# Four buffers instead of two for an expert layer's gathered rows, and loops over four tiles on every engine

## What was changed

`XG` gets four buffers, with four gather semaphores, used in turn. In the turn of tile t GpSimd issues the gather of tile t+5, after the transpose and the gate copy of tile t+1 as before; five gathers are issued ahead of the loop instead of three. The gather and scatter semaphores are now shared by the two experts stages, with an offset for the second. ScalarE, VectorE and GpSimd get loops over four tiles, as TensorE has. The scatters keep their two buffers and their order.

```diff
-        IDC = sb("IDC", 4, i32)
+        IDC = sb("IDC", 6, i32)
...
-        XG = ftake(2 * XW).rearrange("p (b n) -> p b n", b=2)
+        AHEAD = 4
+        XG = ftake(AHEAD * XW).rearrange("p (b n) -> p b n", b=AHEAD)
...
-        R = [{**ROUTE, **{n: sem(f"{n}_{f}") for n in ("gath0", "gath1", "scat0", "scat1")}} for f in range(2)]
+        ROWS = {n: sem(f"route_{n}") for n in ("gath0", "gath1", "gath2", "gath3", "scat0", "scat1")}
+        R = [{**ROUTE, **ROWS}, {**ROUTE, **ROWS}]
...
-            gath, scat = (r["gath0"], r["gath1"]), (r["scat0"], r["scat1"])
+            gath, scat = [r[f"gath{b}"] for b in range(AHEAD)], (r["scat0"], r["scat1"])
+            gathered = [16 * f * len(range(b, SLOTS_T, AHEAD)) for b in range(AHEAD)]
+            scattered = [16 * f * len(range(b, SLOTS_T, 2)) for b in range(2)]
...
-            def gather(t, p):
-                need(eng, r["tr"], t - 1)
-                need(eng, r["gate"], t - 1)
+            def gather(t, b):
+                need(eng, r["tr"], t - AHEAD + 1)
+                need(eng, r["gate"], t - AHEAD + 1)
                 eng.wait_ge(r["idx"], 1)
-                st(eng.tensor_copy(IDC[:, p:p + 1], IDX[:, ds(t, 1)]))
+                st(eng.tensor_copy(IDC[:, b:b + 1], IDX[:, ds(t, 1)]))
                 st.after()
-                eng.indirect_dma_start(out=XG[:, p, :], out_offset=None, in_=xn_dram,
...
+                eng.indirect_dma_start(out=XG[:, b, :], out_offset=None, in_=xn_dram,
...
-            def pe_transpose(t, h, p):
+            def pe_transpose(t, turn, b):
                 need(eng, r["xt"], t)
-                eng.wait_ge(gath[p], 16 * (h + 1))
+                eng.wait_ge(gath[b], 16 * (turn + 1) + gathered[b])
...
-                        if there(t + 3):
-                            gather(t + 3, o)
+                        if there(t + AHEAD + 1):
+                            gather(t + AHEAD + 1, (2 * odd + p + 1) % AHEAD)
                         scatter(t, h, p)
                         st.clear()
...
-                for t in range(3):
-                    gather(t, t % 2)
+                for t in range(AHEAD + 1):
+                    gather(t, t % AHEAD)
...
-            looped = SLOTS_T // 2 - (2 if eng_name == "pe" else 1 + 6 * splits)
+            looped = SLOTS_T // 2 - 2 - 6 * splits
             body(0)
-            if eng_name == "pe":
-                with eng.Fori(0, (looped - 1) // 2) as g:
-                    body(2 * g + 1, odd=1)
-                    body(2 * g + 2, odd=0)
-            else:
-                with eng.Fori(1, looped) as h:
-                    body(h, odd=0)
+            with eng.Fori(0, (looped - 1) // 2) as g:
+                body(2 * g + 1, odd=1, turn=g)
+                body(2 * g + 2, odd=0, turn=g + 1)
```

More of the change, by code:

```diff
@@ L679, in slot @@
                 return eng.snap(register, min_val=0, max_val=1)
-            def gather(t, p):
-                need(eng, r["tr"], t - 1)
-                need(eng, r["gate"], t - 1)
+            def gather(t, b):
+                need(eng, r["tr"], t - AHEAD + 1)
+                need(eng, r["gate"], t - AHEAD + 1)
                 eng.wait_ge(r["idx"], 1)
-                st(eng.tensor_copy(IDC[:, p:p + 1], IDX[:, ds(t, 1)]))
+                st(eng.tensor_copy(IDC[:, b:b + 1], IDX[:, ds(t, 1)]))
                 st.after()
-                eng.indirect_dma_start(out=XG[:, p, :], out_offset=None, in_=xn_dram,
-                                       in_offset=bass.IndirectOffsetOnAxis(ap=IDC[:, p:p + 1], axis=0)
-                                       ).then_inc(gath[p], 16)
+                eng.indirect_dma_start(out=XG[:, b, :], out_offset=None, in_=xn_dram,
+                                       in_offset=bass.IndirectOffsetOnAxis(ap=IDC[:, b:b + 1], axis=0)
+                                       ).then_inc(gath[b], 16)
             def scatter(t, h, p):
@@ L693, in scatter @@
                 if not (isinstance(t, int) and t == 0):
-                    eng.wait_ge(scat[1 - p], 16 * (h + p))
-                st(eng.tensor_copy(IDC[:, 2 + p:3 + p], IDX[:, ds(t, 1)]))
+                    eng.wait_ge(scat[1 - p], 16 * (h + p) + scattered[1 - p])
+                st(eng.tensor_copy(IDC[:, AHEAD + p:AHEAD + p + 1], IDX[:, ds(t, 1)]))
                 st.after()
-                eng.indirect_dma_start(out=acc, out_offset=bass.IndirectOffsetOnAxis(ap=IDC[:, 2 + p:3 + p], axis=0),
+                eng.indirect_dma_start(out=acc, out_offset=bass.IndirectOffsetOnAxis(ap=IDC[:, AHEAD + p:AHEAD + p + 1], axis=0),
                                        in_=YO[:, p, :], in_offset=None, compute_op=ALU.add
                                        ).then_inc(scat[p], 16)
-            def pe_transpose(t, h, p):
+            def pe_transpose(t, turn, b):
                 need(eng, r["xt"], t)
-                eng.wait_ge(gath[p], 16 * (h + 1))
+                eng.wait_ge(gath[b], 16 * (turn + 1) + gathered[b])
                 for k in range(KD):
-                    i = eng.transpose(BK[4][:, k * P:(k + 1) * P], XG[:, p, k * P:(k + 1) * P], ident)
+                    i = eng.transpose(BK[4][:, k * P:(k + 1) * P], XG[:, b, k * P:(k + 1) * P], ident)
                 i.then_inc(r["tr"], 1)
@@ L770, in dve_xt, with dve_hidden @@
                 eng.tensor_tensor(XFL[:, p], BK[4][:, 0:D], XFH[:, p].bitcast(f32), ALU.subtract).then_inc(r["xt"], 1)
-            def dve_hidden(t, p, rest):
+            def dve_hidden(t, p, rest, b):
                 take_expert(p)
@@ L776, in dve_hidden @@
                 need(eng, r["yo"], t - 1)
-                eng.tensor_copy(GATE[:, p:p + 1], XG[:, p, D:XW][:, ds(e, 1)]).then_inc(r["gate"], 1)
+                eng.tensor_copy(GATE[:, p:p + 1], XG[:, b, D:XW][:, ds(e, 1)]).then_inc(r["gate"], 1)
                 need(eng, r["gated"], t - 1)
@@ L798, in dve_out @@
                 e = expert(p)
-                need(eng, scat[p], 16 * h)
+                need(eng, scat[p], 16 * h + scattered[p])
                 eng.wait_ge(r["y"], t + 1)
@@ L805, in there, with body @@
                 return not isinstance(x, int) or x < SLOTS_T
-            def body(h, parts=(0, 1), odd=None):
-                odd = h % 2 if odd is None else odd
+            def body(h, parts=(0, 1), odd=None, turn=None):
+                odd, turn = (h % 2, h // 2) if odd is None else (odd, turn)
                 for p in parts:
@@ L822, in body @@
                         if there(t + 2):
-                            pe_transpose(t + 2, h + 1, p)
+                            pe_transpose(t + 2, turn + odd, at)
                         if there(t + 1):
@@ L841, in body @@
                         if there(t + 1):
-                            dve_hidden(t + 1, o, t)
+                            dve_hidden(t + 1, o, t, (2 * odd + p + 1) % AHEAD)
                         else:
@@ L870, in experts @@
                 dve_xt(1, 1)
-                dve_hidden(0, 0, None)
+                dve_hidden(0, 0, None, 0)
             def weight_part(n):
@@ L899, in experts @@
             if eng_name == "pool":
-                eng.wait_ge(scat[0], 16 * (SLOTS_T // 2 + 1))
-                eng.wait_ge(scat[1], 16 * (SLOTS_T // 2))
+                eng.wait_ge(scat[0], 16 * (SLOTS_T // 2 + 1) + scattered[0])
+                eng.wait_ge(scat[1], 16 * (SLOTS_T // 2) + scattered[1])
         block = ctx.enter_context(nc.Block())
```

## What the kernel has to compute

```python
def _L0_ffn_ref(x, Wr, br, Wl1, bl1, Wl2, bl2, biases_N):
    D, H, N, K = (256, 512, 8, 2)
    ...
    scores_BSN = jnp.einsum('bsd,nd->bsn', x, Wr) + br
    w_BSN = jax.nn.softmax(scores_BSN, axis=-1)
    _, idx_BSK = jax.lax.top_k(scores_BSN + biases_N[None, None, :], K)
    ...
    h_NM2H = jnp.einsum('md,ndh->nmh', x_MD, Wl1) + bl1[:, None, :]
    a_NMH, b_NMH = (h_NM2H[..., :H], h_NM2H[..., H:])
    y_NMD = jnp.einsum('nmh,nhd->nmd', jax.nn.silu(a_NMH) * b_NMH, Wl2) + bl2[:, None, :]
    ...
    y_MD = jnp.einsum('mn,nmd->md', ew_MN, y_NMD)

x = x + attn_a(layernorm(x)); x = x + ffn(layernorm(x))
x = x + attn_b(layernorm(x)); x = x + ffn(layernorm(x))
```

## Baseline

| | |
|---|---|
| median of 3 runs | 1855.97 us (1854.76 to 1856.77) |
| profiled execution, its own time | 1857.58 us |
| its span | 1855.8 us |
| TensorE matmuls busy | 1611.6 us, 87% |
| VectorE busy | 1323.7 us, 71% |
| ScalarE busy | 795.0 us, 43% |
| GpSimd busy | 738.8 us, 40% |
| mean granted TensorE clock | 0.948 |
| first and last L706 of the first experts stage | 606.1 and 992.1 us |
| first and last L706 of the second | 1447.4 and 1833.2 us |

### Profiler output for the unedited kernel

One profiled execution on the slowest core, in us unless ns is written; L12 is line 12 of the kernel. 1 busy time (PEld: TensorE's weight loads), 2 busy tenths in 40 slices (PEclk: granted clock), 3 DMA queues, 4 the chain that ended last, 5 costly groups with the idle time before them and its releaser, 6 DMA issues. The chain is left out here.

```text
span 1855.8 us, 35792 instructions
## 1 busy us (share of the span) xinstructions
PE 1611.6 (87%) x9680; PEld 1365.9 (74%) x9681; DVE 1323.7 (71%) x3042; ACT 795.0 (43%) x1648; POOL 738.8 (40%) x845
## 2 busy tenths in 40 slices
PE   3799999999873899999995799999994899989997
PEld 3778778778753677777774588888883677777776
DVE  6368888888858567667664577777768666667665
ACT  2478888888840222222231344444430222222221
POOL 2222544544510455555574222112110455555554
PEclk9999999999975899999998899999995899999999
DMA  4000333443445445453533203100002155453532
GB/s 150 29 1 23 124 133 132 154 139 130 153 142 207 132 114 119 103 129 72 139 67 61 97 24 108 39 28 23 23 29 105 36 118 114 91 137 74 127 78 41
DMA packets 119554, 173.60 MB, mean 94 GB/s; under 512 B 20912, under 2 KB 74416, under 8 KB 119120
## 3 DMA queue, kind: packets, MB, share of 16 engines
q1 hardware_dynamic: 92096, 134.76, 22.1%
q0 software_dynamic: 27408, 38.22, 12.6%
HBM read 111.73 MB, written 61.21 MB: 93 GB/s over the span
## 5 line engine op out<-in xcount | busy, mean ns | idle before, releaser
L765 ACT ACTIVATE HIDDEN_HI<-BK 128x512 fp32r<-128x512 f32 x142 | 85.0, 598 | 554.8 <-PE BK L732 554.8
L719 PE MATMUL BK<-RING,TOKENS_HI 128*128 x568 | 242.3, 427 | 2.3 <-SPq L557 2.3
L722 PE MATMUL BK<-RING,TOKENS_HI 128*128 x568 | 230.3, 405 | 4.0 <-issue 4.0
L725 PE MATMUL BK<-RING,TOKENS_LO 128*128 x568 | 227.7, 401 | 0.0
L244 PE MATMUL BK<-RING,HIDDEN_HI 128*128 x568 | 169.6, 299 | 3.5 <-DVE HIDDEN_LO L845 3.1
L685 POOL COPY IDC<-IDX 128x1 int32 (+1 forms) x142 | 103.2, 727 | 150.1 <-DVEq L147 130.1
L245 PE MATMUL BK<-RING,HIDDEN_HI 128*128 x568 | 161.3, 284 | 0.0
L687 POOL DMA_INDIRECT KEEP<-xn_dram,IDC x142 | 144.7, 1019 | 41.0 <-POOL IDC L685 41.0
L246 PE MATMUL BK<-RING,HIDDEN_LO 128*128 x568 | 159.3, 280 | 0.0
L1111 DVE SCALAR_TENSOR_TENSOR PHASE<-PHASE 128x256 f32<-128x256 f32 x288 | 124.7, 495 | 28.7 <-ACT PHASE L1459 28.7
L1822 POOL TENSOR_TENSOR KEEP<-KEEP,PHASE 128x512 f32<-128x512 f32 x32 | 40.0, 1251 | 246.3 <-PE BK L2059 245.0
(11 more groups left out here) (306 smaller groups left out, 4827.3 us busy)
## 6 DMA issues: line engine op xcount, KB each, us to landing
RING<-w_split SPq DMA_DIRECT2D x96, 512.0 KB, 4.3
X<-in_w SPq DMA_DIRECT2D x24, 512.0 KB, 3.6
w_split<-SPLIT_HI SPq DMA_DIRECT2D x24, 512.0 KB, 3.5
w_split<-SPLIT_LO SPq DMA_DIRECT2D x24, 512.0 KB, 4.3
X<-in_b SPq DMA_DIRECT2D x2, 4096.0 KB, 15.7
X<-in_u SPq DMA_DIRECT2D x2, 2048.0 KB, 12.4
X<-in_u SPq DMA_DIRECT2D x16, 256.0 KB, 2.9
acc_dram<-KEEP SPq DMA_DIRECT2D x16, 256.0 KB, 3.2
```

The costliest lines, as they stand in the source:

```text
L719: eng.matmul(out, XFH[:, p, x], hi, start=k == 0, stop=False)
L722: eng.matmul(out, XFH[:, p, x], lo, start=False, stop=False)
L725: i = eng.matmul(out, XFL[:, p, x], hi, start=False, stop=k == KD - 1)
```

## Timing with the edit

Faster: a run takes 1.5% less time than it did.

The changed kernel takes 1826.56 us (median of 4, 1825.55 to 1827.88) against 1855.37 us for the kernel before (median of 4), a ratio of 0.9845 with a 95% interval of 0.9832 to 0.9857. That is 28.8 us less (1.55%). The forecast was 1830 us. Times of the kernel before differ a little from one set of runs to the next (1855.37, 1854.63 and 1853.13 us), so each experiment is compared with the one measured beside it.

The account below looks back on a forecast made before the run. TensorE was taken to set the pace in both experts stages, held up by late gathers beside weight loads. Of 39.6 us of waits a third was counted lost, so 1856 - 26 = 1830 us, range 1816 to 1846 us.

Parts of the forecast that it names:

- TensorE sets the pace, and the gathers hold it up where weights are loaded: Both experts stages: TensorE busy 19.83 of 20 us when quiet, 16.86 beside weight loads, waiting for gathered tiles at L706.
- GpSimd comes to the gather late, because its scatter had to wait for the one before: Experts stages: GpSimd issues a gather late when the preceding scatter waited for its predecessor, 5.72 us.
- The gather before is asked for less than two tiles ahead: Kernel before: 0.77 us index copy, 4.75 us landing and GpSimd's lateness exceed one tile; lead under two tiles.
- 39.6 us of waits go: L706 waits of 31.0 and 23.1 us, less first-tile waits of 9.0 and 5.5 us, should go: 22.0 + 17.6.
- A third is lost, because the scatters' lag comes back as a wait for a free output buffer: Scatters need over 6 us a tile against about 5.0 us of TensorE work; VectorE then waits, leaving 26 us gained.
- One late weight load stays: Experts stages: one wait for late expert weights remains after the change; no separate size given.
- Longer loop bodies cost nothing: Longer loops on engines other than TensorE priced at nothing, since TensorE already loops over four tiles.
- The strongest way to the other side: Rival: scatters carry the whole lag, doubled loop bodies cost code fetches, 1862 us; slower by over 0.2% given 0.05.

## Afterwards

### Why the prediction was right in its size and wrong about what is lost

The main cause: the change issues each gather of token rows two tiles earlier, and so takes away TensorE's waits for gathered rows while an expert's weights are loaded. The kernel went from 1855.37 to 1826.56 us. With the loops over four tiles alone it took 1851.52 us, with four buffers and the gather at its old place 1856.11 us, and with four buffers and the gather one tile earlier 1826.11 us, against 1854.63 us of the kernel before measured beside these three. So the lead is the gain, and one tile of it would have done.

- *TensorE sets the pace, and the gathers hold it up where weights are loaded: right.* The kernel before with the weight loads cut to 8 of 128 partitions took 1815.94 us without any change to its buffers. In quiet stretches a gather landed in 2.8 us, and 3.07 us lay between issue and use; beside a weight load it landed in 4.6 us. That the loads slow the gathers agrees with the Trainium skill, "DMA: Bandwidth & Descriptors", section "Issuing engines are not separate DMA queues": DMAs started by different engines end up on the same 16 DMA engines and interleave.
- *GpSimd comes to the gather late, because its scatter had to wait for the one before: nearly nothing.* Of the 39.6 us of waits inside the stages, 35.4 us lay outside the place where GpSimd also splits weights. Had these gathers landed in 2.9 us with the issue times they had, 1.2 us would be left. The longest wait, 2.49 us, came after GpSimd had waited 2.96 us for a scatter; its gather had a lead of 2.5 us and landed in 5.0 us, so most of it too was the landing. GpSimd's waits for scatters even went up with the change (18.7 to 23.0 us and 21.1 to 25.5 us), while those of TensorE for rows went away.
- *The gather before is asked for less than two tiles ahead: right but loose.* In quiet stretches it was issued 3.07 to 3.54 us ahead of its use, less than one tile of 5.0 us. Had this been read off the timeline, it would have told that one tile more is enough. The Trainium skill, "DMA: Bandwidth & Descriptors", section "Rules for kernel authors", says to issue a DMA early and wait for it late; this case shows that early means earlier than the landing in the busiest stretch.
- *39.6 us of waits go: right.* TensorE waited 31.0 and 23.1 us for gathered rows, and 9.0 and 5.4 us are left, both for a stage's first tile. That is 39.7 us.
- *A third is lost, because the scatters' lag comes back as a wait for a free output buffer: wrong.* No such wait of VectorE is in the trace after. The forecast took the 5.72 us of one scatter, among the slowest, for what each needs beside a load; by the median it was 4.1 us in one such stretch, and with the 0.52 us of copy that fits into a tile of 5.0 us. The loss was 39.7 - 31.5 = 8.2 us in the stages, not 13, and lay elsewhere. The waits for late weights grew from 2.3 to 3.5 + 4.3 = 7.8 us, by 5.5 us: a load takes 24.9 us in six parts one after the other, and the faster tiles are done with a short expert sooner. And the four-buffer form is slower where nothing waits: with the weight loads cut in both kernels, and waits for gathers left out, it took 1.4 us more in each stage, 2.8 us together. 5.5 + 2.8 = 8.3 us meets the 8.2 us.
- *The rest cancels.* The full weight loads made the stages of the kernel before 42.8 us longer than those of the same kernel with light loads, 38.6 us of it in waits for rows and weights; they made those of the changed kernel 11.8 us longer, 7.8 us of it in waits. What goes beyond the waits, the falls of TensorE's clock among it, was 4.2 and 4.0 us. Each of these is read from one profile, so the sums can be off by about a microsecond.
- *One late weight load stays: right in kind.* It was named and given no price of its own. In the kernel after it comes in both stages and is the longest wait left inside them. The two tiles that had to wait took 10.57 and 10.86 us from transpose to transpose, where others at the same place of the loop take 5.66 and 5.06 us, 10.7 us more together; with the loads cut the changed kernel took 1815.07 us, 11.5 us less.
- *Longer loop bodies cost nothing: right.* Alone they gave 3.1 us (ratio 0.9986, 0.9974 to 0.9997). That the four-buffer form has a price was left out of the forecast: it was 4.6 us slower than the loops alone while the gather stood at its old place.
- *The strongest way to the other side, a wait that only changes its name and loop bodies that cost time, 1862 us: neither came.* That time had been put down without a sum.

The median came 3.4 us below the forecast of 1830 us: 29.7 us of span saved instead of 26, because the loss was put at 13 us and was 8 us. That the forecast stands so near is in part luck: a third was a round guess with the wrong reason, and two costs that had no price, late weights and slower tiles, came to something of the same order.

### What to carry to other kernels

For a prefetched transfer, read the time from issue to use against its time to land in the busiest stretch, not in the quiet one: here 3.07 us held against 2.8 us and failed against 4.6 us. Then add the least lead that covers the difference, and ask which transfer becomes the next late one; here it was the weights, worth about 11 us. Buffers by themselves gain nothing when the issue stays where it is (1856.11 against 1854.63 us).

### What the runs showed of the hardware

Beside weight loads in parts of 512 KB the gather of 128 rows landed in 4.6 us instead of 2.8 us, but the scatter of 128 rows in 4.1 instead of 3.9 us, medians of four each in the kernel before; single scatters took up to 5.9 us on its chain that ended last.

The granted clock fell after some pauses of TensorE. The kernel after, by stretch (columns as in the stages above: us, busy time of TensorE matmuls, TensorE weight loads, VectorE, ScalarE and GpSimd, clock, DMA share, GB/s):

```profile
1737.00:1741.00 4.00, 1.06 (x9) 0.85 (x8) 1.62 (x3) 0.00 (x0) 2.45 (x5) 1.00 0.72 167
1741.00:1745.00 4.00, 2.66 (x8) 2.06 (x9) 0.00 (x0) 0.00 (x0) 1.18 (x1) 0.72 0.44 96
1745.00:1749.00 4.00, 4.00 (x25) 3.69 (x23) 3.07 (x6) 1.39 (x3) 1.19 (x2) 0.85 0.12 34
```

TensorE waits 4.3 us for the weights, and the clock is then at its lower level, 1.2 GHz instead of 2.4 GHz, for part of two stretches (0.72 and 0.85 of full). By these rows that loses 4 x 0.28 + 4 x 0.15 = 1.7 us (an estimate), so a late load costs more than its wait. Five stretches of 20 us inside the stages of before had 0.91, and two of after. Those of before each held a wait of 1.8 to 2.5 us for gathered rows; another wait of 1.88 us, at 1662.68 us, left the clock at 1.00.

A tile takes slightly longer with four buffers. With light weight loads the starts of the token transposes repeat every 5.01, 5.14, 5.01 and 5.66 us with two buffers and every 5.04, 5.13, 5.06 and 5.66 us with four. The loops are not the cause, since with the loops alone the quiet tiles keep the times of two buffers. What else in the four-buffer form costs those hundredths was not found.
